# Layer 1 of a four-layer graph network: the sources' score parts are added by VectorE instead of by identity products on TensorE

## What was changed

The identity products are left out. After `add_weighted` of a step VectorE waits for the group's remaining products and for its tiles, and adds the ring's score parts to them, item by item, into a row in SBUF that `clamp_scores` then reads. The scores of successive groups go to two PSUM banks by turns, so `group_scores(g)` waits until VectorE has taken group g - 2. TensorE no longer waits for the gathered tiles here.

```diff
+        score_rows = stg_flat[:, 864:864 + 2 * P].rearrange("p (n i) -> p n i", n=2)
+        s_added4 = sem("group_scores_joined")
         def score_at(i):
-            return PS[:, 4 + i // CH % 2, i % CH * H:(i % CH + 1) * H]
+            return PS[:, 4 + i // G % 2, i % G * H:(i % G + 1) * H]
...
                     def group_scores(g):
-                        at = group_values(mybir.EngineType.PE, item_slots, g, 0, G, 0, RT1 - 1)
                         j = node_tiles(mybir.EngineType.PE, tab1, g * G, NV)
-                        tiles = pe.value_load(item_slots[0:1, g, G:G + 1], min_val=1, max_val=NT)
-                        if g % (CH // G) == 0 and g * G // CH >= 2:
-                            pe.wait_ge(*visit(g * G // CH - 2, 1))
+                        if g >= 2:
+                            pe.wait_ge(s_added4, g - 1)
                         pe.wait_ge(s_hot, 2 * g + 2)
-                        pe.wait_ge(s_landed, tiles + NT)
                         for k in range(G):
-                            pe.matmul(score_at(g * G + k), onehT[:, g % SL, k, :], ad[:, bass.ds(j[k], 1), :].rearrange("p o h -> p (o h)"), start=True, stop=False)
-                            mm = pe.matmul(score_at(g * G + k), ident[:, :], ring1[:, bass.ds(at[k] * W1C + D, H)], start=False, stop=True)
+                            mm = pe.matmul(score_at(g * G + k), onehT[:, g % SL, k, :], ad[:, bass.ds(j[k], 1), :].rearrange("p o h -> p (o h)"), start=True, stop=True)
                         mm.then_inc(s_spread4, 1)
...
+                    def add_source_parts(g):
+                        at = group_values(mybir.EngineType.DVE, item_slots, g, 0, G, 0, RT1 - 1)
+                        tiles = dve.value_load(item_slots[0:1, g, G:G + 1], min_val=1, max_val=NT)
+                        dve.wait_ge(s_spread4, g + 1)
+                        dve.wait_ge(s_landed, tiles + NT)
+                        if g % (CH // G) == 0 and g:
+                            dve.wait_ge(*piece(g * G // CH - 1, 1))
+                        for k in range(G):
+                            i = (g * G + k) % CH
+                            ins = dve.tensor_tensor(score_rows[:, g * G // CH % 2, i * H:(i + 1) * H], score_at(g * G + k), ring1[:, bass.ds(at[k] * W1C + D, H)], ALU.add)
+                        ins.then_inc(s_added4, 1)
+
                     def clamp_scores(c):
                         i = c * CH
-                        dve.wait_ge(s_spread4, (c + 1) * (CH // G))
-                        ch.link(dve.tensor_tensor(sc.rearrange("p (i h) -> p i h", h=H), PS[:, 4 + c % 2, 0:P].rearrange("p (i h) -> p i h", h=H),
+                        dve.wait_ge(s_added4, (c + 1) * (CH // G))
+                        ch.link(dve.tensor_tensor(sc.rearrange("p (i h) -> p i h", h=H), score_rows[:, c % 2, :].rearrange("p (i h) -> p i h", h=H),
                                                   tab1["ok"][:, i:i + CH].unsqueeze(2).to_broadcast([P, CH, H]), ALU.add))
...
                         if step > LAG:
                             add_weighted(step - LAG - 1)
+                        if step < NG4:
+                            add_source_parts(step)
```

More of the change, by code:

```diff
@@ L206, in gnn_stack @@
         of_late = 8 * D
+        stg_flat = stg[:, :, :, :].rearrange("p b n d -> p (b n d)")
         exp_rows = score_w[:, of_late:of_late + 2 * CH * 8].rearrange("p (n i f) -> p n i f", n=2, f=8)
         sc, minus_d, starts_b, seg_max = (score_w[:, of_late + (4 + n) * P:of_late + (5 + n) * P] for n in range(4))
+        score_rows = stg_flat[:, 864:864 + 2 * P].rearrange("p (n i) -> p n i", n=2)
         smalls = of_late + 8 * P
@@ L213, in gnn_stack @@
         pick_item = score_w[:, smalls + 8:smalls + 8 + CH]
-        stg_flat = stg[:, :, :, :].rearrange("p b n d -> p (b n d)")
         reset1, fwd, rev = stg_flat[:, 0:P + 1], stg_flat[:, 132:132 + P], stg_flat[:, 264:264 + P + 1]
```

## The computation

```python
def gat_conv(h, src, dst, W, att_src, att_dst, gat_b, n):
    xh = (h @ W).reshape(n, H, C)
    a_src = jnp.einsum('nhc,hc->nh', xh, att_src)
    a_dst = jnp.einsum('nhc,hc->nh', xh, att_dst)
    alpha = jax.nn.leaky_relu(a_src[src] + a_dst[dst], NEG_SLOPE)
    amax = jax.ops.segment_max(alpha, dst, num_segments=n)
    alpha = jnp.exp(alpha - amax[dst])
    denom = jax.ops.segment_sum(alpha, dst, num_segments=n)
    alpha = alpha / denom[dst]
    msg = xh[src] * alpha[:, :, None]
    out = jax.ops.segment_sum(msg, dst, num_segments=n)
    return out.reshape(n, H * C) + gat_b
```

## Where the time went without the edit

| | |
|---|---|
| median of 3 runs | 3343.1 us (3335.89 to 3348.01) |
| profiled execution: time, span | 3341.91 us, 3339.8 us |
| layer 1's edge stage: first score product to last | 625.2 to 1269.8 us |
| its gathers on GpSimd: first to last start | 615.4 to 1200.1 us |
| 1000 to 1100 us: TensorE, VectorE, GpSimd busy | 96.48, 54.48, 71.89 us |
| 1000 to 1100 us: granted TensorE clock | 0.50 |
| 100 to 600 us (layer 0): TensorE busy, granted clock | 249.47 of 500 us, 0.57 |
| 2500 to 2800 us: TensorE busy, granted clock | 169.72 of 300 us, 0.73 |

### Its profile

How to read it: one execution, slowest core, us unless ns; L and a number is a source line. 1 busy time by engine, 2 the same in 40 slices (tenths; PEclk the granted TensorE clock), 3 DMA queues, 4 the chain that set the end, 5 groups by cost and what they waited for, 6 DMA issues and landing times.

```text
span 3339.8 us, 47432 instructions
## 1 busy us (share of the span) xinstructions
PE 2124.4 (64%) x10462; PEld 1894.7 (57%) x10463; DVE 1667.4 (50%) x4761; ACT 882.8 (26%) x2229; POOL 1856.8 (56%) x1913
## 2 busy tenths in 40 slices
PE   5554445599999995455777787736667544444452
PEld 3443335589999995324677777735556233333342
DVE  5665445345555557654444444465555633333335
ACT  2222222322222220211222222219993200000012
POOL 7777773477667720005777777715551067777730
PEclk6665556655555555787777777758888855555566
DMA  3221110433333310056556655525551222212200
GB/s 83 52 55 52 53 52 23 110 97 96 91 89 98 91 52 28 0 158 144 103 103 110 107 104 103 103 42 136 124 128 39 114 91 53 53 52 53 53 24 19
DMA packets 245209, 261.85 MB, mean 78 GB/s; under 512 B 36482, under 2 KB 197937, under 8 KB 245108
## 3 DMA queue, kind: packets, MB, share of 16 engines
q1 hardware_dynamic: 180260, 114.16, 15.4%
q0 software_dynamic: 56448, 116.57, 15.2%
q10 hardware_dynamic: 8400, 29.95, 2.7%
HBM read 194.89 MB, written 65.66 MB: 78 GB/s over the span
## 4 chain that ended last, share of the span: by engine, by line
PE 31%; POOL 29%; issue 16%; DVE 14%; DVEq 4%; DMA 4%; ACT 1%; SPq 0%; ACTq 0%; POOLq 0%
POOL gathered L622 22%; POOL gathered L603 6%; PE PS L1150 6%; PE PS L1112 5%; PE PS L970 5%; PE PS L1111 5%; DVE wide L1450 4%; PE PS L1212 2%; DMA gathered<-table,ix 2%; PE PS L1206 2%; PE PS L1190 1%; POOL pool_rows L635 1%; DVEq L404 1%; DVEq L1450 1%; PE PS L1200 1%
## 5 line engine op out<-in xcount | busy, mean ns | idle before, releaser
L940 PE MATMUL PS<-gathered,oneh 128*128 x1792 | 449.4, 430 | 552.0 <-SPq L489 220.0
L603 POOL DMA_INDIRECT gathered<-table,ix x516 | 489.0, 948 | 483.9 <-issue 473.5
L940 PEld LDWEIGHTS PS<-gathered,oneh 128*128 128x128 f32 x1792 | 387.0, 319 | 616.0 <-issue 615.9
L635 POOL DMA_INDIRECT pool_rows<-table,item_i x416 | 423.7, 1019 | 244.1 <-issue 120.8
L622 POOL DMA_INDIRECT gathered<-table,src_tiles x416 | 394.3, 948 | 294.6 <-SPq L463 168.1
L622 POOL DMA_INDIRECT gathered<-in_x_dram,item_i x416 | 397.2, 955 | 132.6 <-issue 125.3
L1450 DVE TENSOR_TENSOR pool_rows<-pool_rows,PS 128x128 f32 x448 | 128.4, 287 | 330.0 <-PE PS L940 281.8
L1111 PEld LDWEIGHTS PS<-wide,gathered 128*128 128x128 f32 x896 | 245.6, 333 | 33.5 <-issue 33.4
L1111 PE MATMUL PS<-wide,gathered 128*128 x896 | 240.8, 339 | 31.9 <-SPq L489 29.8
L1150 PE MATMUL PS<-gathered,oneh 128*128 128x136 f32 x896 | 242.5, 452 | 23.8 <-DVE gathered L1711 23.8
L1112 PE MATMUL PS<-pool_rows,ident 128*128 x896 | 254.2, 354 | 0.0
(11 more groups left out here) (376 smaller groups left out, 3484.6 us busy)
## 6 DMA issues: line engine op xcount, KB each, us to landing
spill<-gathered SPq DMA_DIRECT2D x132, 258.0 KB, 6.7
gathered<-spill SPq DMA_DIRECT2D x132, 258.0 KB, 3.2
gathered<-rel_rows ACTq DMA_DIRECT2D x56, 512.0 KB, 3.9
table<-wide SPq DMA_DIRECT2D x26, 512.0 KB, 2.6
gathered<-table,ix POOLq DMA_INDIRECT x516, 2.5
gathered<-in_x_dram,item_i POOLq DMA_INDIRECT x416, 2.5
pool_rows<-table,item_i POOLq DMA_INDIRECT x416, 2.6
table<-pool_rows SPq DMA_DIRECT2D x26, 256.0 KB, 3.0
```

The lines of the kernel that those rows point to most:

```text
L603: pool.indirect_dma_start(ring[:, b, k, 0:width], None, table, bass.IndirectOffsetOnAxis(ap=ix[:, b, k:k + 1], axis=0)).then_inc(s_rows[b] ...
L635: pool.indirect_dma_start(ring1[:, q % RT1 * W1C:(q % RT1 + 1) * W1C], None, table1, bass.IndirectOffsetOnAxis(ap=src_tiles[:, q:q + 1], a ...
L940: mm = pe.matmul(sums_in(b, k, D), oneh[:, b, k, :], slots_flat[:, bass.ds(at[k] * D, D)], start=True, stop=True)
```

## On the chip

Run time went up by 3.4%.

The changed kernel took 3456.6 us (median of 4 runs, 3454.45 to 3459.67) against 3342.91 us before (median of 4): 113.7 us more, a ratio of 1.0342, 95% interval 1.0322 to 1.0363. The forecast was slower, 3430 us.

The account below looks back on a forecast made before the run. TensorE and VectorE waiting on each other were taken as the bound: 6.3 us plus visits, about 7.1, at clock 0.57 6.7 to 6.9 a step against 5.94, +85 to +95 us over 99 steps; 3430 us, range 3370 to 3490.

Parts of the forecast that it names:

- the ring: Layer 1's edge stage: scatter, scores, adds and weighing wait in turn on TensorE and VectorE, 6.3 us a step, about 7.1 with visits.
- GpSimd would be next: Same stage: with the identity products gone and nothing else binding, GpSimd's gathers set the step at 4.9 us.
- the granted clock rises to 0.57: TensorE in the same stage: near 60% busy, its 3.8 us shrink to 3.35, the step to 6.7 to 6.9 us.
- The other side: Same stage: clock rises far or the ring is looser, GpSimd's 4.9 us binds, 3240 us; chance of faster 0.09.

## Review

### Why the prediction was right, and where it was short

The main cause of the measured outcome, +113.7 us, is a ring of waits made by the order of VectorE's program. VectorE adds the source parts of a step after TensorE's scores of that step and only then weighs the rows for the next scatter; TensorE does scatter and scores in that order. With nothing but VectorE's order changed, the adds one step later and behind the weighing, the kernel took 3317.3 us: 139 us less than the changed kernel's 3456.6, and 0.8% less than before. The balance by runs: the identity products taken away with nothing put in their place, -93 us (3251.1); the adds on VectorE in an order without the ring, +66 us (3317.3); the ring, +139 us (3456.6).

- *TensorE bounds a step, and without the identity products GpSimd would be next, 3240 us.* Right: with those products left out alone the kernel took 3251.1 us, 57% of its chain from 800 to 1100 us were gathers, and a step took 4.92 us, where the prediction had 4.9.
- *A ring closes, scatter 2.11, scores 1.71, adds 0.6, then 1.7 to 2.0 until the next scatter, 6.3 us, with the visits about 7.1.* Right as a whole: 7.06 us a step over 40 steps, and 6.49 in one without a visit (a share of the work on the maxima). There scatter and scores are 3.70 us rather than 3.82, adds and handover 0.8 rather than 0.6, and from the start of the one-hot build to the scatter 2.06.
- *At 60% busy the granted clock rises to 0.57 and the step falls to 6.7 to 6.9 us.* This step failed. TensorE was 58% busy and its granted clock stayed at 0.50, 1.2 GHz, in every stretch of 100 us of the steady part (700 to 1400 us). The clock of other stages with a like busy share was no guide, and the kernel before had a stretch that spoke against it: 2800 to 3200 us, 173.98 of 400 us busy at 0.50. Without this term the prediction's 6.9 to 7.2 us a step, against 5.94 before, give 95 to 125 us for 99 steps, and the measured 7.06 gives 111; the kernel lost 113.7. The term was also taken off too small: 3.8 us shrunk to 3.35 leave 6.45 to 6.75 us a step, not 6.7 to 6.9, and that is +50 to +80 us, not the +85 to +95 of the forecast. So that 3430 lay within 27 us of 3456.6 is in part luck: by its own terms the forecast would have been 3393 to 3423.
- *What lies in the ring.* The prediction put the one-hot build first and register loads as an extra of up to 0.3 us. In a step without a visit the chain of waits goes through the loads: 0.66 us of load and 0.26 of issue behind the last add. With the build alone moved ahead of the adds the kernel gained 7 us, with the loads alone 24, with both 79; from the first add to the weighing such a step took 1.61 us as it was, 1.58, 1.15 and 0.58. They run side by side, the build on the engine and the loads on its sequencer. The Trainium skill, Perfetto Trace Analysis, "DVE / Act Engine Instruction", says that the sequencer goes on to the next instruction once it has pushed one into the wait queue; the trace agrees, since in that step the load (to 1030.55 us) goes on beside the build (1029.80 to 1030.54).
- *The other side, GpSimd's pace at 3240 us.* It could not come even in the open order: with the adds one step later VectorE bound at 5.66 us a step, and its chain from 800 to 1100 us went through its own sequencer, 19% of it through the register loads of the adds and of the weighing. That the new loads and addresses are the price, +66 us against the kernel without them, is argued: no run took them away alone in that order.

Doubling the four adds cost 23 us, 0.23 us in each of 99 steps, where the second four hold VectorE for 0.27 us. The first four hold it for 0.50 us, at most 50 us in 99 steps. So the adds themselves are the smaller part of the 139 us; what costs is that two engines take turns.

### What to carry to other kernels

When work moves from one engine to another in an unrolled pipeline, write down both engines' program order for one step and look for a cycle: here an add that depends on this step's products stood ahead of work that does not depend on them. Placing a consumer one step later, behind what others wait for, was worth 139 us and no instruction. When one item is taken out of a ring and nothing moves, look for what runs beside it on the sequencer before the ring is given up as the cause: 7 and 24 us alone were 79 us together.

### What the runs showed of the hardware

In the changed kernel a granted clock of 0.50 held over 700 us (700 to 1400) with TensorE 58 to 60% busy, in bursts of 3.7 us and gaps of about 3. The kernel before had 0.50 in the same stage with TensorE 96% busy, and 0.50 again from 2800 to 3200 us at 43%; layer 0, 50% busy (249.47 of 500 us), had 0.57, and 2500 to 2800 us, 57% busy (169.72 of 300 us), had 0.73. In these rows busy share alone does not tell the clock.

Register loads of VectorE's sequencer in the changed kernel (engine queue, operation: ns min/median/max, first and last start):

```profile
L400 DVEq TENSOR_LOAD <-item_slots x224: 339/966/992, 617.2 to 1419.7; - x112
...
L1648 DVEq TENSOR_LOAD <-item_slots x112: 309/317/325, 617.6 to 1378.4; - x112
...
L406 DVEq TENSOR_LOAD <-item_i x356: 337/344/702, 693.2 to 3333.8; - x178
```

The load of a group's four ring slots takes 0.97 us at the median, that of four node tiles 0.34, that of one value 0.32.

But the slot loads are of two kinds. In the kernel before, VectorE's 112 of them, one for each group in order, took about 0.34 us for groups 0, 4, 8 and so on (28 loads, median 343 ns) and about 0.97 us for all the others (84, median 970 ns); in the changed kernel it is 56 and 168 on VectorE, and on TensorE 56 of about 0.34 and 168 of about 1.01. A group's row of `item_slots` is five 4-byte numbers long, 20 bytes, so every fourth row starts at a multiple of 16 bytes from the first; the loads of four node tiles start at multiples of 16 bytes each, and 355 of 356 took under 0.4 us. So where the row starts seems to set the price, 0.6 us a load; no run moved the rows, so this is not shown.

The Trainium skill, DMA: Bandwidth & Descriptors, "Latency and other measured facts", gives about 600 ns as the floor of such a load. The rows of 0.32 and 0.34 us lie below it, and here the measurement decides. In the changed kernel two slot loads (0.81 us on average) and two of about 0.33 stand in every step of VectorE, 2.3 us of its sequencer that no busy share shows.
